# Cross-attention's first keys staged in DRAM half by half, its first queries copied directly, and VectorE's copy of transposed probabilities moved to the head of its slot

## The chip, the cores and the metric

The kernel runs on one core of a Trainium2 chip. The metric is the time of one execution in device microseconds (us). The median of three runs of the kernel before is 883.45 us (882.94 to 884.42). TensorE is called PE here, VectorE DVE, ScalarE ACT, GpSimd POOL and SyncE SP; SP issues nearly all DMAs.

## The reference

One decoder layer in float32 on 16 sequences of 128 tokens with 256 channels. Three blocks follow each other, each with a layer norm ahead of it and a residual behind it:

```
x = x + attn(layernorm(x))                 # 16 heads of 64 channels, no mask
x = x + xattn(layernorm(x), ctx, mask)     # 16 heads of 16 channels, keys and values from ctx
x = x + ffn(layernorm(x))                  # 8 experts of 512 hidden units

# xattn
Q, K, V = proj(q, Wq, bq), proj(ctx, Wk, bk), proj(ctx, Wv, bv)
scores = einsum('bhqd,bhkd->bhqk', Q, K) / sqrt(16)
probs  = softmax(where(mask, scores, -1e9))
out    = einsum('bhqk,bhkd->bhqd', probs, V) reshaped, times Wo.T, plus bo
```

The change touches cross-attention alone.

## The kernel before, in words

**Tiling.** The 2048 tokens go in four groups of 512 (four tiles of 128 tokens). A first phase (`ph` 0) does self-attention for the four groups, a second one (`ph` 1) cross-attention, a third one the experts. Phases and groups overlap: a group's work is cut into slots, and in each slot every engine does its part of several quads (a quad is four score matrices of 128 x 128, in one PSUM bank).

**Two halves of a number.** Products that need full float32 precision are made from a rounded part (`hi`, index 0) and the rest (`lo`, index 1). For queries and keys of cross-attention ACT writes the rounded part (`qk_evac`, L1056 for queries, L1067 for keys) and DVE the rest (`qk_low`, L1253 for queries, L1266 for keys). The semaphores `qk_hi` and `qk_lo` count them.

**The stacks of cross-attention.** A head has 16 channels, so one score matmul would use 16 of PE's 128 rows. The kernel therefore stacks three products on 96 partitions: in `KS` (keys) blocks of 32 partitions hold hi, lo, hi, and in `QS` (queries) hi, hi, lo. Within a block of 32 partitions the keys of two heads stand on 16 partitions each (index `h`), with zeros in the other head's place, set by POOL (`k_zero`). `u` counts pairs of heads, four in each of the two head halves `r`. The stacks are made by DMA, since partitions change: SP writes `KP` and `Q` into a DRAM tensor `stage` (L602, L610) and reads them back in the new order (L622 for keys, 16 partitions each, L632 for queries, 32 partitions each). In the timeline a DMA's source and goal have the names of the SBUF tensors: `KP`, `Q`, `KS` and `QS` all lie in `arena`.

**The first two pairs** of the first group and the first head half (`PAIRS_FIRST = 2`) take another way in the kernel before: SP copies them directly from SBUF to SBUF, twelve copies for the keys (L642, 32 KB each) and six for the queries (L650, 64 KB each). PE's first scores of cross-attention wait for these eighteen (`kq_first`); the other two pairs follow through DRAM and are awaited by the fifth slot's scores (`kq_in`).

**What sets the order.** Each engine's program is written out in order by the tables `PE_ORDER`, `ACT_ORDER`, `DVE_ORDER`, `POOL_ORDER`: in each slot the engine goes through a row of the table, and each entry has a lag in slots for phase 0 and for later phases. SP's order is the order of its code. An engine executes its program in order, and a wait on a semaphore holds up all that stands behind it on that engine. In a cross-attention slot, DVE takes the reciprocal of the row sums of the quad two slots back (`inverse`, L1294; POOL's product L1553 waits for it), and in every second slot it copies the transposed probabilities of the quad four slots back from PSUM to SBUF (`probs`, L1302; in the other slots ACT does that, L1111). PE's transposes (L811) all go into one PSUM bank, `T`, so those of the next quad wait for that copy; PE's product with the values (L839) reads what was copied. L791 and L803 are the scores of cross-attention, L791 the first matmul of a slot.

Of the kernel before, what the change touches and what calls it, by code (L numbers as in the profile page):

```python
# [3 lines left out]

# [3 lines left out]
F32 = mybir.dt.float32  # L9
# [37 lines left out]
def nth(count, ph, g, i):  # L47

    return count.credit + GROUPS * sum(count.per[:ph]) + g * count.per[ph] + i + 1
# [40 lines left out]


KQ_IN = 9 * 16
KQ_FIRST = 18 * 16
PAIRS_FIRST = 2
STAGED = 2 * 16


def build(nc, x, ctxT, mask, pieces, gateT, biases, rows, out):
    with ExitStack() as ctx:
# [6 lines left out]
        def sem(name):  # L106
            return ctx.enter_context(nc.semaphore(name))
# [152 lines left out]
        q_staged = [sem("q_staged0"), sem("q_staged1")]  # L260
        kq_in = [sem("kq_in0"), sem("kq_in1")]
        kq_first = sem("kq_first")
        sp_gate = sem("sp_gate")
        ng_done = sem("ng_done")
        pe_gate = sem("pe_gate")
# [215 lines left out]
        def acc_v(g, job):  # L481

            if opening(g) and job == 1:
# [30 lines left out]
             ("max", "quad", (0, 0)), ("residual", "residual", (4, 6)),  # L514
             ("v", "v_out", (0, 0)), ("xp", "xp_out", (0, 0)), ("qk", "qk_out", (0, 0)), ("stats", "stats", (0, 0)),
             ("aggr", "aggr", (0, 0)), ("norm", "norm", (0, 0))),
            (("inverse", "quad", (1, 2)), ("probs", "quad", (2, 4)), ("out", "quad", (3, 5)),
             ("v", "v_out", (0, 0)), ("max", "quad", (0, 0)), ("xt1", "xt1_out", (0, 0)),
             ("qk", "qk_out", (0, 0)), ("xt0", "xt0_out", (0, 0)), ("stats", "stats", (0, 0)),
             ("aggr", "aggr", (0, 0)), ("norm", "norm", (0, 0)), ("residual", "residual", (4, 6))),  # L520
# [29 lines left out]
        @block.sync  # L550
        def _(sp):
            def tokens(g):
                sp.dma_start(xs[:, TILES * g:TILES * (g + 1), :], x[g]).then_inc(x_in, 16)

            def context(g):
                sp.dma_start(craw[:, :].rearrange("p (k t) -> p k t", k=KD),
                             ctxT[g]).then_inc(c_in, 16)

            for t in range(2):
                sp.dma_start(xs[:, t:t + 1, :], x[0][:, t:t + 1, :]).then_inc(x_tile[t], 16)  # L560
            for i in range(4):
                sp.dma_start(wst[:, i, :], pieces[w_piece(i)]).then_inc(w_in[i], 16)
            for j in range(4, N1 + N2):

                weight_ready(sp, j - 4)
                sp.dma_start(wst[:, j % 4, :], pieces[w_piece(j)]).then_inc(w_in[j % 4], 16)
                if 6 <= j < 5 + GROUPS:
                    tokens(j - 5)
                if j == 10:
                    context(0)  # L570

            def experts(g):

                for j in range(4):
                    m = 4 * g + j
                    if isinstance(g, int) and m == EARLY:
                        sp.wait_ge(pv_ps, nth(SLOT_F2, 1, GROUPS - 1, QUADS - 1))
                    if not isinstance(g, int) or m >= EARLY:
                        sp.wait_ge(e_split, m - 3)
                    elif m >= 3:  # L580
                        sp.wait_ge(e_split, m - 2)
                    sp.dma_start(raw_expert(m) if isinstance(g, int) else wst[:, j, :],
                                 pieces[N1 + N2 + m]).then_inc(w_in[j], 16)

            def stack_free(g, r):

                if opening(g):
                    if r:
                        sp.wait_ge(oproj, nth(OPROJ, 0, GROUPS - 1, CHUNKS1 - 1))
                    else:  # L590
                        sp.wait_ge(k_zero, 2)
                        sp.wait_ge(qk_ps, nth(QK, 0, GROUPS - 1, 15))
                else:
                    sp.wait_ge(scores_ps, nth(SLOT, 1, g, 8 * r + 7 - QUADS))

            def stage_keys(g, r):

                sp.wait_ge(qk_lo, nth(QK_F1, 1, g, CROSS.index((r, 1))))
                if g > 0:
                    sp.wait_ge(kq_in[r], KQ_IN * g)  # L600
                for s in range(2):
                    sp.dma_start(stage[r, 0, s], KP[:, r, s, :].bitcast(F32)).then_inc(k_staged[r], 16)  # L602

            def stage_queries(g, r):

                sp.wait_ge(qk_lo, nth(QK_F1, 1, g, CROSS.index((r, 0))))
                if g > 0:
                    sp.wait_ge(kq_in[r], KQ_IN * g)
                for s in range(2):
                    sp.dma_start(stage[r, 1, s], Q[:, r, s, :].bitcast(F32)).then_inc(q_staged[r], 16)  # L610

            def stack_keys(g, r):

                us = slice(PAIRS_FIRST if g == r == 0 else 0, 4)
                if g == 0 and r == 1:
                    sp.wait_ge(k_zero, 4)
                else:
                    stack_free(g, r)
                sp.wait_ge(k_staged[r], STAGED * (g + 1))
                for i, s in enumerate((0, 1, 0)):  # L620
                    for h in range(2):
                        sp.dma_start(KS[32 * i + 16 * h:32 * i + 16 * h + 16, r, us, h, :].bitcast(F32),  # L622
                                     stage[r, 0, s].rearrange("(u h d) t -> h d u t", h=2, d=DH2)[h][:, us, :]
                                     ).then_inc(kq_in[r], 16)

            def stack_queries(g, r):

                us = slice(PAIRS_FIRST if g == r == 0 else 0, 4)
                stack_free(g, r)
                sp.wait_ge(q_staged[r], STAGED * (g + 1))  # L630
                for i, s in enumerate((0, 0, 1)):
                    sp.dma_start(QS[32 * i:32 * i + 32, r, us, :].bitcast(F32),  # L632
                                 stage[r, 1, s].rearrange("(u d) t -> d u t", d=32)[:, us, :]
                                 ).then_inc(kq_in[r], 16)

            def first_keys():

                for i, s in ((0, 0), (2, 0), (1, 1)):
                    sp.wait_ge((qk_hi, qk_lo)[s], nth((QK, QK_F1)[s], 1, 0, 0))
                    for u, h in itertools.product(range(PAIRS_FIRST), range(2)):  # L640
                        at, to = 32 * u + 16 * h, 32 * i + 16 * h
                        sp.dma_start(KS[to:to + 16, 0, u, h, :].bitcast(F32),  # L642
                                     KP[at:at + 16, 0, s, :].bitcast(F32)).then_inc(kq_first, 16)

            def first_queries():

                for i, s in ((0, 0), (1, 0), (2, 1)):
                    sp.wait_ge((qk_hi, qk_lo)[s], nth((QK, QK_F1)[s], 1, 0, 1))
                    for u in range(PAIRS_FIRST):
                        sp.dma_start(QS[32 * i:32 * i + 32, 0, u, :].bitcast(F32),  # L650
                                     Q[32 * u:32 * u + 32, 0, s, :].bitcast(F32)).then_inc(kq_first, 16)

            for g in range(GROUPS):
                if g + 1 < GROUPS:
                    sp.wait_ge(c_lo, nth(CTX, 1, g, 0))
                    context(g + 1)
                if g == 0:
                    stack_free(0, 0)
                    first_keys()
                    stage_keys(0, 0)  # L660
                    first_queries()
                    stage_queries(0, 0)
                    stack_keys(0, 0)
                    stack_queries(0, 0)
                    stage_queries(0, 1)
                    stage_keys(0, 1)
                    stack_keys(0, 1)
                    stack_queries(0, 1)
                else:
                    for r, is_key in CROSS:  # L670
                        (stage_keys if is_key else stage_queries)(g, r)
                        (stack_keys if is_key else stack_queries)(g, r)
            sp.wait_ge(c_lo, nth(CTX, 1, GROUPS - 1, 0))
            for g in range(4):
                experts(g)
            with sp.Fori(4, MCH // 4) as g:
                experts(g)
            for g in range(GROUPS):
                for j in range(2):

                    sp.wait_ge(fin, 2 * g + j + 1)
                    sp.dma_start(out[g][:, 2 * j:2 * j + 2, :], yo[:, 2 * j:2 * j + 2, :]).then_inc(out_dma, 16)
            sp.wait_ge(out_dma, GROUPS * 32)
# [3 lines left out]
        def _(pe):  # L687
# [89 lines left out]
            def scores(ph, g, n):  # L777
# [4 lines left out]
                if ph == 1 and g == 0 and n == 0:  # L782
                    pe.wait_ge(kq_first, KQ_FIRST)
                elif ph == 1 and n % 8 == (4 if g == 0 and n < 8 else 0):
                    pe.wait_ge(kq_in[n // 8], KQ_IN * (g + 1))
                if ph == 1 and n == 0 and opening(g):
                    pe.wait_ge(ready_v, 2)
                pe.wait_ge(exped, nth(SLOT_F2, ph, g, n - 2))
# [215 lines left out]
        def _(act):  # L1004
# [35 lines left out]
            def qk_evac(ph, g, job):  # L1040
# [6 lines left out]
                    act.wait_ge(ready_b, 2)  # L1047
                    act.wait_ge(ready, 3)
                if ph == 1 and g > 0:
                    act.wait_ge((k_staged if is_k else q_staged)[c], STAGED * g)  # L1050
                if ph == 1 and g == 0 and job == 2:
                    act.wait_ge(scores_ps, nth(SLOT, 0, GROUPS - 1, QUADS - 1))
                act.wait_ge(qk_ps, nth(QK, ph, g, job))
# [669 lines left out]
```

## Time and profile before

| | |
|---|---|
| median of three runs | 883.45 us |
| the profiled execution | 884.03 us |
| its span (first to last instruction) | 882.2 us |
| busy: PE, DVE, ACT, POOL | 847.1, 535.3, 599.7, 303.6 us |
| share of PE in the chain that ended last | 77% |
| mean granted clock of PE | 0.99 of full speed |

The span is what the profile sees; the profiled execution's own time holds 1.8 us more around it. Durations of instructions are from this one execution. "Granted clock" is the share of full speed at which the chip let PE run: 1.00 is 2.4 GHz, 0.50 is 1.2 GHz. A bracket behind a row of the timeline gives the idle time of the engine before this instruction and what ended it. A row with `xN` stands for N instructions in a run. Cross-attention begins on PE with the scores at about 333 us of the span and ends at about 505 us; the experts follow.

### The profile page before, as it was taken

The page shows a single profiled execution, that of the slowest core. Times are in us where ns is not written, and L with a number is a line of the kernel's source. Part 1 is how long each engine was busy: PE and PEld are TensorE (multiplying, and loading weights), DVE is VectorE, ACT ScalarE, POOL GpSimd, SP SyncE. Part 2 cuts the span into 40 slices and gives each one's busy share as a digit, 9 for nine tenths or more (in the row PEclk, how much of TensorE's full clock was granted, in tenths as well). Part 3 has the DMA queues.
Part 4 walks back from the last instruction along what each step waited for, and adds up shares of the span by engine and source line. Part 5 has one row for each costly group of instructions (what it writes and reads, how often), then busy time and mean ns, then how long its engine had stood idle before and what let it go on. Part 6 is the DMA issues. An engine that isn't in the chain of part 4 may idle for free.

```text
span 882.2 us, 17345 instructions
## 1 busy us (share of the span) xinstructions
PE 847.1 (96%) x6043; PEld 745.9 (85%) x6043; DVE 535.3 (61%) x1127; ACT 599.7 (68%) x1724; POOL 303.6 (34%) x350
## 2 busy tenths in 40 slices
PE   8999999999999987999998899999999999999998
PEld 7898989889998976676666689998999999999997
DVE  6898898888889866676667564554233322342223
ACT  6999888878887874878788657654544445444543
POOL 5575655445565665575665520000000000000000
PEclk9999999999999998999999899999999999999999
DMA  6210000000000018466574222300000000000000
GB/s 209 82 61 25 1 1 1 2 1 2 1 25 1 1 52 203 120 154 147 111 164 98 71 84 85 101 7 25 2 1 1 24 0 0 0 25 1 1 1 25
DMA packets 23086, 42.25 MB, mean 48 GB/s; under 512 B 3544, under 2 KB 4064, under 8 KB 23008
## 3 DMA queue, kind: packets, MB, share of 16 engines
q1 hardware_dynamic: 22128, 40.64, 17.2%
q8 instruction: 45, 0.74, 0.3%
q10 hardware_dynamic: 880, 0.60, 0.2%
q14 instruction: 33, 0.27, 0.1%
HBM read 29.96 MB, written 10.49 MB: 46 GB/s over the span
## 4 chain that ended last, share of the span: by engine, by line
PE 77%; DVE 9%; ACT 6%; POOL 3%; issue 2%; DMA 1%; SPq 1%; ACTq 0%; POOLq 0%
PE Y L691 26%; PE A L691 25%; PE S L691 15%; PE T L811 4%; ACT probs L1098 3%; PE O L828 2%; DVE arena L1260 2%; DVE nm L1289 1%; PE O L831 1%; POOL probs L1553 1%; PE S L791 1%; PE O L839 1%; POOL arena L1575 1%; DVE arena L1184 1%; DVE PT L1184 1%
## 5 line engine op out<-in xcount | busy, mean ns | idle before, releaser
L1184 DVE TENSOR_TENSOR PT<-probs,PT 128x512 fp32r<-128x512 f32 x128 | 89.7, 701 | 227.6 <-ACT PT L1164 227.6
L691 PEld LDWEIGHTS Y<-arena,PT 128*128 128x128 f32 x1536 | 199.9, 191 | 11.4 <-DVE PT L1184 1.4
L1098 ACT ACTIVATE probs<-S,nm 128x128 f32<-128x128 f32 x512 | 181.1, 370 | 38.0 <-DVE nm L1289 26.4
L691 PE MATMUL Y<-arena,PT 128*128 128x256 f32 x1536 | 203.9, 283 | 0.4
L1553 POOL TENSOR_TENSOR probs<-probs,rinv 128x512 f32<-128x512 f32 x128 | 133.3, 1042 | 157.9 <-DVE rinv L1294 157.8
L691 PE MATMUL A<-XT,arena 128*128 128x512 f32 x612 | 160.8, 397 | 1.3 <-DVE arena L1260 0.7
L1164 ACT ACTIVATE PT<-probs 128x512 fp32r<-128x512 f32 x128 | 80.8, 631 | 103.8 <-PE Y L691 103.4
L691 PEld LDWEIGHTS A<-XT,arena 128*128 128x128 f32 x612 | 107.8, 189 | 22.6 <-DVE arena L1260 3.9
L1289 DVE TENSOR_REDUCE nm<-S 128x4 f32<-128x512 f32 x128 | 87.9, 686 | 46.5 <-PE S L803 34.6
L1098 ACT ACTIVATION_READ_ACCUMULATOR probs<-S,nm 128x1 f32 x512 | 106.5, 208 | 0.0
L691 PE MATMUL S<-XT,arena 128*128 128x512 f32 x384 | 99.9, 395 | 0.0
L811 PE MATMUL T<-ident,probs 128*128 128x128 f32 x512 | 80.8, 281 | 7.2 <-DVE probs L1302 6.9
L691 PEld LDWEIGHTS S<-XT,arena 128*128 128x128 f32 x384 | 68.0, 189 | 11.5 <-issue 0.2
L691 PE MATMUL Y<-arena 128*128 128x256 f32 x480 | 71.7, 286 | 5.2 <-POOL arena L1575 5.2
L1312 DVE SCALAR_TENSOR_TENSOR oraw<-O,bias,opart 64x256 f32<-64x256 f32 x128 | 61.0, 477 | 18.5 <-ACT opart L1116 16.8
L811 PEld LDWEIGHTS T<-ident,probs 128*128 128x128 f32 x512 | 57.7, 143 | 14.4 <-issue 11.9
L691 PEld LDWEIGHTS Y<-arena 128*128 128x128 f32 x480 | 63.6, 193 | 7.0 <-POOL arena L1575 6.9
L1133 ACT ACTIVATE probs<-A,bias 128x512 f32<-128x512 f32 x64 | 43.7, 684 | 36.6 <-PE A L691 36.5
L1133 ACT ACTIVATE probs<-S,bias 128x512 f32<-128x512 f32 x64 | 43.7, 683 | 36.1 <-PE S L691 36.1
L1548 POOL TENSOR_TENSOR rstd<-ve,mhalf 128x4 f32<-128x4 f32 x12 | 12.6, 1047 | 156.9 <-DVE ve L1199 156.9
L1575 POOL TENSOR_TENSOR arena<-oraw,arena 128x256 fp32r<-128x256 f32 (+1 forms) x72 | 58.2, 809 | 5.2
L691 PEld LDWEIGHTS S<-arena 128*128 128x128 f32 x384 | 54.3, 189 | 5.7 <-DVE arena L1253 0.6
(137 smaller groups left out, 1378.6 us busy)
## 6 DMA issues: line engine op xcount, KB each, us to landing
wst<-in_pieces SPq DMA_DIRECT2D x43, 256.0 KB, 2.6
stage<-arena SPq DMA_DIRECT2D x32, 256.0 KB, 2.3
arena<-stage SPq DMA_DIRECT2D x45, 128.0 KB, 4.2
arena<-stage SPq DMA_DIRECT2D x21, 256.0 KB, 4.2
craw<-in_ctxT SPq DMA_DIRECT2D x4, 512.0 KB, 4.6
out<-craw SPq DMA_DIRECT2D x8, 256.0 KB, 2.3
xs<-in_x SPq DMA_DIRECT2D x3, 512.0 KB, 4.5
craw<-in_pieces SPq DMA_DIRECT2D x6, 256.0 KB, 2.8
```

The costliest lines, as they stand in the source:

```text
L691: mm = pe.matmul(acc, lhs[a], rhs[b], start=first and i == 0, stop=last and i == 2, skip_group_check=shared)
L811: mm = pe.transpose(T[:, u * P:(u + 1) * P], probs[:, n % 4, u * P:(u + 1) * P], ident[:, :])
L828: pe.matmul(O[:, u * P:(u + 1) * P], v4.rearrange("p s c -> p (s c)"), PT[:, n % 2, 0, u * P:(u + 1) * P], start=True, stop=False, skip_gr ...
L1098: last = act.activation(probs[:, n % 4, u * P:(u + 1) * P], S[n % 2][:, u * P:(u + 1) * P], ACT.Exp, bias=nm[:, n % 4, u:u + 1], accum_out ...
L1133: act.activation(probs[:, m % 4, :], H[m % 4][:, :], ACT.Gelu, bias=bias[:, B1 + m:B1 + m + 1]).then_inc(act_done, 1)
L1164: act.activation(PT[:, m % 2, 0, :], probs[:, m % 4, :], ACT.Copy).then_inc(h_hi, 1)
L1184: dve.tensor_tensor(out_, src, hi.bitcast(F32), ALU.subtract).then_inc(sem_, 1)
L1260: last = dve.scalar_tensor_tensor(K[rows_, c % 2, 1, :, h, :], bank[rows_, :].rearrange("p (b c) -> p b c", b=TILES), bias[rows_, BK1 + c: ...
L1289: dve.tensor_reduce(nm[:, n % 4, :], s3, axis=AX.X, op=ALU.max, negate=True).then_inc(maxed, 1)
L1312: last = dve.scalar_tensor_tensor(oraw[h * DH1:(h + 1) * DH1, n % 2, 0:256].rearrange("p (b c) -> p b c", b=2), o4[:, :, h, :], bias[0:DH1 ...
L1553: pool.tensor_tensor(p3, p3, rinv[:, n % 4, :].unsqueeze(2).to_broadcast([P, 4, P]), ALU.mult).then_inc(normed, 1)
L1575: pool.tensor_tensor(to[:, 1, :], raw, to[:, 0, :].bitcast(F32), ALU.subtract).then_inc(o_lo, 1)
```

## The change

On the way into cross-attention, the keys of the first group and first head half no longer go by direct copies for two pairs and through DRAM for the other two. All four pairs go through DRAM, with one staging write for each of the two parts: the rounded part is written as soon as ACT has made it (`first_keys(0)`), the rest when DVE has made it (`first_keys(1)`), each with a semaphore of its own (`k_first`). Six stacks for all four pairs follow (`first_stack`), and PE's first scores wait for these six and the six direct query copies, which stay and are spread between the others. The waits of later groups on the counts of `kq_in` and `k_staged` are set to the new numbers. ACT waits for `k_first` before it overwrites the first keys in group 1.

In DVE's table for cross-attention, the copy of transposed probabilities now stands ahead of the reciprocal.

```diff
-KQ_FIRST = 18 * 16
+KEYS_IN = 6 * 16
+KQ_FIRST = KEYS_IN + 6 * 16
 PAIRS_FIRST = 2
+def kq(r, g):
+
+    return KQ_IN * g - (KEYS_IN if r == 0 and g > 0 else 0)
...
+def keys_staged(r, g):
+
+    return STAGED * (g - (r == 0))
...
-            (("inverse", "quad", (1, 2)), ("probs", "quad", (2, 4)), ("out", "quad", (3, 5)),
+            (("probs", "quad", (2, 4)), ("inverse", "quad", (1, 2)), ("out", "quad", (3, 5)),
...
-            def first_keys():
-
-                for i, s in ((0, 0), (2, 0), (1, 1)):
-                    sp.wait_ge((qk_hi, qk_lo)[s], nth((QK, QK_F1)[s], 1, 0, 0))
-                    for u, h in itertools.product(range(PAIRS_FIRST), range(2)):
-                        at, to = 32 * u + 16 * h, 32 * i + 16 * h
-                        sp.dma_start(KS[to:to + 16, 0, u, h, :].bitcast(F32),
-                                     KP[at:at + 16, 0, s, :].bitcast(F32)).then_inc(kq_first, 16)
-
-            def first_queries():
-
-                for i, s in ((0, 0), (1, 0), (2, 1)):
-                    sp.wait_ge((qk_hi, qk_lo)[s], nth((QK, QK_F1)[s], 1, 0, 1))
-                    for u in range(PAIRS_FIRST):
-                        sp.dma_start(QS[32 * i:32 * i + 32, 0, u, :].bitcast(F32),
-                                     Q[32 * u:32 * u + 32, 0, s, :].bitcast(F32)).then_inc(kq_first, 16)
+            def first_keys(s):
+
+                sp.wait_ge((qk_hi, qk_lo)[s], nth((QK, QK_F1)[s], 1, 0, 0))
+                sp.dma_start(stage[0, 0, s], KP[:, 0, s, :].bitcast(F32)).then_inc(k_first[s], 16)
+
+            def first_stack(i, s):
+
+                sp.wait_ge(k_first[s], 16)
+                for h in range(2):
+                    sp.dma_start(KS[32 * i + 16 * h:32 * i + 16 * h + 16, 0, :, h, :].bitcast(F32),
+                                 stage[0, 0, s].rearrange("(u h d) t -> h d u t", h=2, d=DH2)[h]
+                                 ).then_inc(kq_first, 16)
+
+            def first_queries(i, s):
+
+                sp.wait_ge((qk_hi, qk_lo)[s], nth((QK, QK_F1)[s], 1, 0, 1))
+                for u in range(PAIRS_FIRST):
+                    sp.dma_start(QS[32 * i:32 * i + 32, 0, u, :].bitcast(F32),
+                                 Q[32 * u:32 * u + 32, 0, s, :].bitcast(F32)).then_inc(kq_first, 16)
...
                 if g == 0:
+                    first_keys(0)
                     stack_free(0, 0)
-                    first_keys()
-                    stage_keys(0, 0)
-                    first_queries()
+                    first_queries(0, 0)
+                    first_keys(1)
+                    first_queries(1, 0)
+                    first_stack(0, 0)
+                    first_stack(2, 0)
+                    first_stack(1, 1)
+                    first_queries(2, 1)
                     stage_queries(0, 0)
-                    stack_keys(0, 0)
                     stack_queries(0, 0)
                     stage_queries(0, 1)
                     stage_keys(0, 1)
...
-                    pe.wait_ge(kq_in[n // 8], KQ_IN * (g + 1))
+                    pe.wait_ge(kq_in[n // 8], kq(n // 8, g + 1))
...
-                    act.wait_ge((k_staged if is_k else q_staged)[c], STAGED * g)
+                    if is_k and c == 0 and g == 1:
+                        act.wait_ge(k_first[0], 16)
+                        act.wait_ge(k_first[1], 16)
+                    elif is_k:
+                        act.wait_ge(k_staged[c], keys_staged(c, g))
+                    else:
+                        act.wait_ge(q_staged[c], STAGED * g)
```

Where instructions move, first SP's program from the load of the second group's context (`craw`) to the first stacks of the second head half, in the kernel before:

```order
L556 DMA craw<-in_ctxT 128x1024
L642 DMA arena<-arena 16x512 x12
L602 DMA stage<-arena 128x512 x2
L650 DMA arena<-arena 32x512 x6
L610 DMA stage<-arena 128x512 x2
L622 DMA arena<-stage 16x2x512 x6
L632 DMA arena<-stage 32x2x512 x3
L610 DMA stage<-arena 128x512 x2
L602 DMA stage<-arena 128x512 x2
L622 DMA arena<-stage 16x4x512 x6
```

And the same stretch of SP's program in the changed kernel (L649 is `first_keys`, L655 `first_stack`, L663 `first_queries`):

```order
L567 DMA craw<-in_ctxT 128x1024
L649 DMA stage<-arena 128x512
L663 DMA arena<-arena 32x512 x2
L649 DMA stage<-arena 128x512
L663 DMA arena<-arena 32x512 x2
L655 DMA arena<-stage 16x4x512 x6
L663 DMA arena<-arena 32x512 x2
L621 DMA stage<-arena 128x512 x2
L642 DMA arena<-stage 32x2x512 x3
L621 DMA stage<-arena 128x512 x2
L613 DMA stage<-arena 128x512 x2
L632 DMA arena<-stage 16x4x512 x6
```

The twelve small key copies and the six half stacks are gone; six full stacks and two single staging writes stand in front of the last two query copies.

DVE's program at one of the first cross-attention slots with a copy, in the kernel before (L1332 adds a residual, L1196 and L1199 belong to the next layer norm):

```order
L1332 TENSOR_TENSOR xs<-Y,xs 128x512
L1196 BN_AGGR mv<-st 128x2 x4
L1199 TENSOR_SCALAR ve<-mv 128x4
L1294 RECIPROCAL rinv<-rsum 128x4
L1302 COPY probs<-T 128x512
L1289 TENSOR_REDUCE nm<-S 128x4
```

And the same place of DVE's program in the changed kernel:

```order
L1355 TENSOR_TENSOR xs<-Y,xs 128x512
L1219 BN_AGGR mv<-st 128x2 x4
L1222 TENSOR_SCALAR ve<-mv 128x4
L1325 COPY probs<-T 128x512
L1317 RECIPROCAL rinv<-rsum 128x4
L1312 TENSOR_REDUCE nm<-S 128x4
```

Copy and reciprocal change places, here and in 30 more slots; in the last of the 32 slots with a copy no reciprocal is left to pass. The programs of PE, ACT and POOL keep their order.

## Rows read from the trace of the kernel before

**Rows 1.** The page's shares of the chain that ended last, by engine.
```profile
PE 77%; DVE 9%; ACT 6%; POOL 3%; issue 2%; DMA 1%; SPq 1%; ACTq 0%; POOLq 0%
```

**Rows 2.** Chain of waits, 317 to 345 us: start us, us, what.
```profile
330.98 2.05 DMA arena<-arena
```

**Rows 3.** Timeline of several engines, 317 to 358 us: start us, us, engine line.
```profile
318.58 7.54 SPq L642 DMA_DIRECT2D arena<-arena  x12
319.02 0.69 ACT L1056 ACTIVATE arena<-A,bias 128x512 fp32r<-128x512 f32 x1 [0.54 <-PE A L691]
320.34 0.74 DVE L1266 SCALAR_TENSOR_TENSOR arena<-A,bias,arena 128x512 fp32r<-128x512 f32 x1
326.59 1.70 PE L691 MATMUL A<-arena,CT 128*128 128x256 f32 x12
327.88 3.69 SPq L650 DMA_DIRECT2D arena<-arena  x6
333.17 0.77 PE L791 MATMUL S<-dropped,identr 128*128 128x512 f32 x1 [4.89 <-DMA arena<-arena]
335.44 2.40 PE L691 MATMUL A<-arena,CT 128*128 128x256 f32 x12
341.88 2.66 SPq L622 DMA_DIRECT2D arena<-stage  x6
350.55 0.48 PE L691 MATMUL A<-arena 128*128 128x512 f32 x1 [1.03 <-issue]
357.78 0.50 PE L791 MATMUL S<-dropped,identr 128*128 128x512 f32 x1
```

**Rows 4.** Landings (us) of single DMAs: issued 359.01, 341.88, 344.11, 346.23, 347.09, 373.57.
```profile
stage<-arena SPq DMA_DIRECT2D x1, 256.0 KB, 2.0
arena<-stage SPq DMA_DIRECT2D x1, 128.0 KB, 2.9
arena<-stage SPq DMA_DIRECT2D x1, 128.0 KB, 5.3
arena<-stage SPq DMA_DIRECT2D x1, 256.0 KB, 5.6
arena<-stage SPq DMA_DIRECT2D x1, 256.0 KB, 6.1
stage<-arena SPq DMA_DIRECT2D x1, 256.0 KB, 3.9
```

**Rows 5.** Issues of staging writes: duration in ns, min/median/max.
```profile
L602 SPq DMA_DIRECT2D stage<-arena x16: 338/432/1194, 326.2 to 464.1; - x16
```

**Rows 6.** Stretches: us, PE, PEld, DVE, ACT, POOL busy, PE clock, DMA share, GB/s.
```profile
328.30:330.40 2.10, 0.00 (x0) 0.00 (x0) 0.00 (x0) 1.11 (x3) 2.10 (x2) 1.00 0.73 241
330.40:337.20 6.80, 4.03 (x18) 3.97 (x19) 2.72 (x6) 1.50 (x8) 1.24 (x3) 0.50 0.64 187
350.90:354.30 3.40, 3.40 (x19) 2.29 (x18) 2.64 (x7) 0.85 (x5) 2.08 (x2) 0.50 0.72 213
```

**Rows 7.** Waits, 340 to 505 us: total us, times, longest.
```profile
POOL probs L1553 <- DVE rinv L1294: 49.2, 41, 3.1
PE T L811 <- DVE probs L1302: 6.9, 10, 1.8
```

**Rows 8.** Timeline of one even slot, 368 to 372 us.
```profile
368.43 0.17 DVE L1294 RECIPROCAL rinv<-rsum 128x4 f32<-128x4 f32 x1
368.51 0.66 DVE L1302 COPY probs<-T 128x512 f32<-128x512 f32 x1
368.68 1.04 POOL L1553 TENSOR_TENSOR probs<-probs,rinv 128x512 f32<-128x512 f32 x1 [2.55 <-DVE rinv L1294]
369.09 0.74 DVE L1321 TENSOR_SCALAR oraw<-O,bias 128x512 f32<-128x512 f32 x1
369.32 0.63 PE L811 MATMUL T<-ident,probs 128*128 128x128 f32 x4 [0.31 <-DVE probs L1302]
371.61 0.27 PE L811 MATMUL T<-ident,probs 128*128 128x128 f32 x1
```

More of the change, by code:

```diff
@@ L3 @@
 from contextlib import ExitStack
-import itertools
 import concourse.bass as bass
@@ L262, in build @@
         kq_first = sem("kq_first")
+        k_first = [sem("k_first_hi"), sem("k_first_lo")]
         sp_gate = sem("sp_gate")
@@ L599, in stage_keys @@
                 if g > 0:
-                    sp.wait_ge(kq_in[r], KQ_IN * g)
+                    sp.wait_ge(kq_in[r], kq(r, g))
                 for s in range(2):
@@ L607, in stage_queries @@
                 if g > 0:
-                    sp.wait_ge(kq_in[r], KQ_IN * g)
+                    sp.wait_ge(kq_in[r], kq(r, g))
                 for s in range(2):
@@ L612, in stack_keys @@
             def stack_keys(g, r):
-                us = slice(PAIRS_FIRST if g == r == 0 else 0, 4)
                 if g == 0 and r == 1:
@@ L618, in stack_keys @@
                     stack_free(g, r)
-                sp.wait_ge(k_staged[r], STAGED * (g + 1))
+                sp.wait_ge(k_staged[r], keys_staged(r, g + 1))
                 for i, s in enumerate((0, 1, 0)):
                     for h in range(2):
-                        sp.dma_start(KS[32 * i + 16 * h:32 * i + 16 * h + 16, r, us, h, :].bitcast(F32),
-                                     stage[r, 0, s].rearrange("(u h d) t -> h d u t", h=2, d=DH2)[h][:, us, :]
+                        sp.dma_start(KS[32 * i + 16 * h:32 * i + 16 * h + 16, r, :, h, :].bitcast(F32),
+                                     stage[r, 0, s].rearrange("(u h d) t -> h d u t", h=2, d=DH2)[h]
                                      ).then_inc(kq_in[r], 16)
```

## The prediction

> **What bounds the kernel now.** I read the page first: TensorE (PE) is on 77% of the chain that ended last [rows 1]. So time is won only where PE stands still, or where something else carries the chain for a stretch. The change touches two places, so I read those two stretches next.
>
> *The way into cross-attention.* The reader should see a chain that runs through the DMA queue for a while. The last six direct copies of the queries are issued one behind the other, the last one's landing takes 2.05 us, and the first scores start on PE after it [rows 2]. The timeline shows why that is late. SP begins to issue twelve direct key copies at 318.58 and needs 7.54 us for them. Then come two writes of the staging tensor and only then the six query copies, from 327.88 on [rows 3]. The data were there much earlier: the rounded query half is ready at 319.02 + 0.69 = 319.71, the low key half at 320.34 + 0.74 = 321.08 [rows 3]. PE has run out of other work at 326.59 + 1.70 = 328.29 and waits 4.89 us for the DMA. SP's issuing is the bound of this stretch: 3.69/6 = 0.62 us for each direct copy of 64 KB, and 7.54/12 = 0.63 us for each of half that size [rows 3].
>
> The wait has a second price. The granted clock falls to half 2.1 us after PE went idle, and PE then works 4.0 us at half clock; the same twelve matmuls take 2.40 us there against 1.70 us before the wait [rows 3, 6]. Four microseconds of full PE at half clock are two lost.
>
> *The slots of cross-attention.* PE's transposes waited for VectorE's (DVE's) copy of the transposed probabilities 10 times, 6.9 us in all; GpSimd (POOL) waited for DVE's reciprocal 49.2 us [rows 7].
>
> **The change, part by part.**
>
> *Keys through DRAM, queries direct.* Twelve key copies go (7.54 us of SP), as do the later second half of the key stacks (six DMAs) and its staging behind the first keys. In their place SP issues, ahead of the first scores: one staging write of the rounded key half, two direct query copies, one staging write of the low half, two direct copies, six stacks of 128 KB read from DRAM, two direct copies. I walk the queue with the durations of before.
> - The rounded keys' write goes out at 318.58, as the first key copy did. A lone write of that size landed after 2.0 us [rows 4], so it is in DRAM by 320.6, before its reader comes. Its cost is hidden behind the work that PE has until 328.29.
> - Two query copies from 319.8 to 321.0, hidden in SP's wait for the low key half (321.08). The low half's write goes out at about 321.2 and takes some 0.45 us: six stacks took 2.66 us to issue, 0.45 us each, and I take the same step for a write [rows 3].
> - Two more query copies, 2 x 0.62: the first stack is issued at about 322.9. The low half has landed (323.2 to 323.6) when its stack comes, four stacks later.
> - Six stacks, then two query copies. Here SP is no longer the bound: in the trace the stacks of the other head half went out 0.45 us apart, yet the first, issued at 341.88, landed after 2.9 us and the last, issued at 344.11, after 5.3 us. From the first issue to the last landing that is 7.53 us, and each stack adds (349.41 - 344.78)/5 = 0.93 us [rows 4]. So the last stack lands at 322.9 + 7.5 = 330.4.
> - The two last query copies are queued behind the stacks. That such queueing happens shows in a staging write issued at 373.57 behind reads: it landed after 3.9 us, not 2.0 [rows 4]. The query reads took 353.19 - 351.83 = 1.36 us for 256 KB at such a time, so 64 KB adds 0.34 us, twice 0.7. All has landed at 331.1, and PE starts at about 331.2 in place of 333.17: **-2.0 us**.
>
> The bounds of this term: if the stacks landed at the query reads' rate (0.68 us for 128 KB) and the direct copies passed beside them, the last would land at 322.9 + 2.9 + 5 x 0.68 = 329.2, a gain of 3.9. If two staging writes met a slow issue such as the 1.19 us one against the usual 0.43 (0.76 more each) [rows 5], PE would start at 332.7, a gain of 0.5. I take 2.0, because the stacks are the same DMAs as those in rows 4.
>
> One page speaks against this part. In the rows, stacks of sixteen partitions land 0.93 us apart, 141 GB/s [rows 4]. The Trainium skill, SBUF — State Buffer, section "Door 1: The DMA port swizzle", says that a DMA's rate goes with the SBUF ports that its partitions reach, and gives sixteen partitions about 109 GB/s. By that figure a stack would take 1.2 us (an estimate from that page), and the gain of this term would shrink to 0.6. The two halves of a stack alternate between different partitions here, and the rows are faster than the rule.
>
> *The clock.* With a gap of 331.2 - 328.3 = 2.9 us the clock still falls at 330.4, since PE will have been idle for 2.1 us by then. The low stretch after the gap of 4.9 us lasted 6.8 us; another one, 350.9 to 354.3, lasted 3.4 us [rows 6]. If the new one is of the short kind, it ends at 333.8, and PE works 2.6 us at half clock in place of 4.0: half the difference, **-0.7**. Bounds: the clock does not fall at all (-2.0), or stays low until 337.2 though PE is back at 331.2 (6.0 us at half, +1.0).
>
> *What comes later in the queue.* The second query pairs and the other head half's stacks are issued after all this. In the trace the last of those lands at 353.19 [rows 4], and the scores that read them begin at 357.78 [rows 3]: 4.6 us to spare. Twelve issues fewer stand ahead of them, so they come no later. The new waits on SP hold back only these DMAs, and ScalarE's new waits at the second group look at writes that landed long before: nothing. If that cover were gone, each microsecond of late stacks would cost one.
>
> *DVE's order.* In 31 of 32 even slots the copy passes the reciprocal. The reciprocal holds the copy up by 368.51 - 368.43 = 0.08 us, and the copy will hold the reciprocal up by about 0.58 us, which is the copy's step to the next instruction, 369.09 - 368.51 [rows 8]. The first is worth something where PE waits for the copy directly. A wait of that kind is the 0.31 us of the transposes at 369.32 [rows 8]; of the 10 I take four to lie on the chain: 4 x 0.08 = **-0.3**, bounds 0 and, with all ten, -0.8. The second is hidden by the slack between POOL's product and the transposes that read it: POOL's product of 368.68 ends at 369.72, and its transposes start at 371.61, 1.9 us later [rows 8]. Where DVE stood waiting for ScalarE's exponentials, the copy now fills the wait; I cost that at nothing, since such a wait lies off PE.
>
> The sum: -2.0 - 0.7 - 0.3 = -3.0. The profiled execution took 884.03 us, so 881.0; the median of the runs is 0.58 lower, 883.45 us, and I forecast 880.4 us for it.
>
> **The rivals.**
> - *No fall of the clock.* The gap is 2.9 us, and the clock held for 2.1 us of the old one; stacks that land 0.8 us earlier are enough. Then -2.0 - 2.0 - 0.3 = -4.3: 879.1 us. Against it: a gap of 1.03 us, ended at 350.55, already stands ahead of the fall at 350.9 [rows 3, 6].
> - *Slower stacks.* The first stacks land as far apart as the query reads of rows 4, 1.36 us in place of 0.93: 322.9 + 2.9 + 5 x 1.36 + 0.7 = 333.3, PE starts 0.2 later than before with the old clock loss, and with 0.3 from DVE it is 883.4 us. For it: staging writes and direct copies go on beside these stacks. Against it: the stacks of rows 4 had query reads behind them and kept their step. The port rule above points the same way, less far.
> - *Taken back.* PE starts earlier and then waits longer at the other head half's stacks. Only 0.3 is left: 883.1 us. Against it: the 4.6 us to spare.
> - *Reciprocal late, slower.* POOL's product starts 0.58 us later in even slots, and the transposes behind it wait. Six slots that pay in full (3.5 us) eat the whole gain; with 16 of 32 it is +9.3 - 3.0 = +6.3, 889.7 us. For it: POOL's 49.2 us behind the reciprocal. Against it: the 1.9 us of slack, which only a slot with POOL already late would lack.
>
> **How the numbers follow.** Forecast 0.50 (its own range 879.3 to 881.8), no fall 0.20, slower stacks 0.13, taken back 0.10, reciprocal 0.07. About 0.2% (1.8 us) is what a measurement of this kernel can tell from no change, so faster means below 881.7. Faster: 0.50 x 0.88 + 0.20 + 0.01 of the slower stacks = 0.65. Slower: the reciprocal and 0.01 of the slower stacks = 0.08. The rest, 0.27, is the same. The range: from 878.2, where early stacks and an unfallen clock come partly together, to 883.4, which takes in the slower stacks and what is taken back, and leaves out the reciprocal.
>
> **What would show it.** In the timeline after: first stack issue near 322.9 and first scores near 331.2, with PE's wait for the DMA near 2.9 us. If PE starts before 330.4 and no slice of the clock is low, the first rival holds; stacks landing 1.2 us apart show the second. PE's waits for the copy should fall by some 0.08 us each, not vanish. POOL's wait for the reciprocal should grow by up to 0.58 us per even slot while PE shows no new wait for POOL; new waits of the transposes for POOL's product would prove me wrong on the sign.

## The result

The changed kernel takes 880.22 us (median of six runs, 879.43 to 882.22); the kernel before took 884.07 us beside it (six runs). The ratio is 0.9962, with a 95% interval of 0.9949 to 0.9975: 3.4 us faster, with room from 2.2 to 4.5. The forecast was 880.4 us.

The profiled execution of the changed kernel is the slowest of its six runs (882.22 us, span 880.4, mean granted clock 0.992; the four of 879.43 to 880.34 us had 0.994 to 0.996). In it PE's work ahead of the way in starts 0.49 us later than in the trace of before (the twelve matmuls at 327.08, not 326.59), in code that the change does not touch. I take these 0.49 us off wherever I compare times of the two traces, and call what is left the lead. The shares on the page stay as they were, in the row that answers to [rows 1]; this row cannot show a gain of 0.4%.

```profile
PE 77%; DVE 9%; ACT 6%; POOL 3%; issue 3%; DMA 1%; SPq 1%; ACTq 0%; POOLq 0%
```

The timeline of the changed kernel on the way in, SP's issues and PE; it answers to [rows 3]:

```profile
319.00 0.33 SPq L649 DMA_DIRECT2D stage<-arena  x1
320.30 1.23 SPq L663 DMA_DIRECT2D arena<-arena  x2
321.61 0.55 SPq L649 DMA_DIRECT2D stage<-arena  x1
322.20 1.14 SPq L663 DMA_DIRECT2D arena<-arena  x2
323.38 2.93 SPq L655 DMA_DIRECT2D arena<-stage  x6
326.36 1.15 SPq L663 DMA_DIRECT2D arena<-arena  x2
327.08 1.70 PE L708 MATMUL A<-arena,CT 128*128 128x256 f32 x12
331.77 0.47 PE L808 MATMUL S<-dropped,identr 128*128 128x512 f32 x1 [2.99 <-DMA arena<-arena]
```

The reader should see two things. SP has issued everything by 327.5, but PE still waits 2.99 us, to 331.77. And the last stacks and the two query copies behind them are on their way for over four microseconds each. The landings of single DMAs show it: the first stack (issued 323.38), the last stack (325.89) and the last two query copies (326.36 and 326.91), the rows that answer to [rows 4]:

```profile
arena<-stage SPq DMA_DIRECT2D x1, 128.0 KB, 3.1
arena<-stage SPq DMA_DIRECT2D x1, 128.0 KB, 4.9
arena<-arena SPq DMA_DIRECT2D x1, 64.0 KB, 4.6
arena<-arena SPq DMA_DIRECT2D x1, 64.0 KB, 4.7
```

Where the lead grows is read from the starts of the first score matmul of each slot (L791 before, L808 after). Three of these rows in the changed kernel, slots 1, 8 and 58:

```profile
336.99 0.48 PE L808 MATMUL S<-dropped,identr 128*128 128x512 f32 x1
...
354.72 0.50 PE L808 MATMUL S<-dropped,identr 128*128 128x512 f32 x1
...
478.64 0.47 PE L808 MATMUL S<-dropped,identr 128*128 128x512 f32 x1 [0.41 <-ACT probs L1121]
```

In the kernel before, slot 8 starts at 357.78 [rows 3], and slots 1 and 58 here:

```profile
338.70 0.48 PE L791 MATMUL S<-dropped,identr 128*128 128x512 f32 x1
...
482.05 0.47 PE L791 MATMUL S<-dropped,identr 128*128 128x512 f32 x1 [0.41 <-ACT probs L1098]
```

For slot 1 the lead is 338.70 - (336.99 - 0.49) = 2.20 us, for slot 58 it is 482.05 - (478.64 - 0.49) = 3.90 us. The same for all kernels of this study, each with the shift of its own twelve matmuls taken off (0.73, 0.66, 0.35, 0.44, 0.18 and 0.52 us in the order of the experiments):

| lead in us at slot | 0 | 1 | 5 | 8 | 16 | 58 |
|---|---|---|---|---|---|---|
| changed kernel | 1.89 | 2.20 | 2.27 | 3.55 | 3.68 | 3.90 |
| way in only | 2.37 | 3.56 | 3.56 | 2.31 | 2.30 | 2.29 |
| VectorE's order only | -0.17 | -0.23 | -0.16 | 1.12 | 0.97 | 1.16 |
| half stacks | 3.57 | 4.76 | 4.83 | 6.11 | 6.24 | 6.44 |
| bridge | 2.26 | 3.45 | 3.52 | 4.81 | 4.94 | 5.13 |
| reciprocal last | 2.26 | 2.58 | 2.63 | 2.29 | 1.34 | -5.96 |
| half stacks, ScalarE's queue | 4.70 | 5.89 | 5.96 | 7.24 | 5.99 | 6.17 |

Three kinds of step stand in this table. The lead at slot 0 is the earlier landing. The steps of 1.2 to 1.3 us between slots 0 and 1 and between 5 and 8 come and go with low stretches of the clock. The slow growth from slot 8 to 58, about 0.33 us, stands in those kernels that have VectorE's new order and no new wait.

The step between slots 5 and 8 has a second companion. The five kernels with VectorE's new order and the reciprocal right behind the copy all gain 1.28 or 1.29 us there, VectorE's order alone among them, with the old way in; their clock stays at 1.00. The two kernels with the old order have a low stretch there: the kernel before from 350.9, the way in alone from 347.0. Whether the order is the cause is not shown. PE's two waits ahead of that place are 1.12 and 1.03 us in the kernel before and 1.05 and 1.09 us in the changed one, the same in sum, and each kernel has one trace.

The stretches of PE's clock in the changed kernel (the column ahead of the last two is the granted clock, 1.00 is 2.4 GHz), which answer to [rows 6]:

```profile
328.80:332.70 3.90, 0.93 (x7) 0.92 (x8) 0.19 (x1) 1.10 (x3) 2.47 (x2) 1.00 0.78 189
332.70:336.10 3.40, 3.40 (x20) 3.40 (x18) 2.81 (x6) 1.50 (x8) 1.65 (x3) 0.50 0.57 185
350.40:354.80 4.40, 4.40 (x46) 3.06 (x38) 2.79 (x7) 3.74 (x18) 2.32 (x3) 1.00 0.29 108
486.30:496.50 10.20, 9.75 (x55) 7.37 (x55) 5.18 (x11) 5.71 (x26) 7.76 (x8) 0.50 0.16 49
```

The clock fell only after PE had started again; the low stretch that the kernel before has from 350.9 to 354.3 is gone; but at the end of cross-attention a low stretch lasts 10.2 us, where before there was this one of 6.8:

```profile
484.00:490.80 6.80, 6.27 (x34) 4.26 (x34) 4.77 (x10) 5.32 (x22) 3.21 (x4) 0.50 0.34 96
```

This long one takes back 1.6 us of the 3.90 before the end: the spans differ by 1.8 us, 2.3 with the shift.

### The profile page after: what moved, and what is told of

Read it like the earlier page. It is cut to its first block, busy times and chain, and to the rows that moved or that the text cites. A ratio compares the mean times of both kernels' runs of the same rounds, so it can differ in the third digit from the quotient of the medians.

```text
span 880.4 us, 17332 instructions
## 1 busy us (share of the span) xinstructions
PE 847.0 (96%) x6043; PEld 745.9 (85%) x6043; DVE 536.1 (61%) x1127; ACT 599.8 (68%) x1724; POOL 303.3 (34%) x350
## 4 chain that ended last, share of the span: by engine, by line
PE 77%; DVE 9%; ACT 6%; POOL 3%; issue 3%; DMA 1%; SPq 1%; ACTq 0%; POOLq 0%
PE Y L708 26%; PE A L708 25%; PE S L708 15%; PE T L828 4%; ACT probs L1121 3%; PE O L845 2%; DVE arena L1283 2%; DVE nm L1312 1%; POOL probs L1576 1%; PE O L848 1%; PE O L856 1%; PE S L808 1%; POOL arena L1598 1%; DVE arena L1207 1%; DVE PT L1207 1%
## 5 line engine op out<-in xcount | busy, mean ns | idle before, releaser
L1598 POOL TENSOR_TENSOR arena<-oraw,arena 128x256 fp32r<-128x256 f32 (+1 forms) x72 | 58.3, 810 | 5.2
```

Source lines behind the costliest of these rows:

```text
L1598: pool.tensor_tensor(to[:, 1, :], raw, to[:, 0, :].bitcast(F32), ALU.subtract).then_inc(o_lo, 1)
```

## The experiments

**The way in alone: VectorE's order put back in the changed kernel.**

```diff
-            (("probs", "quad", (2, 4)), ("inverse", "quad", (1, 2)), ("out", "quad", (3, 5)),
+            (("inverse", "quad", (1, 2)), ("probs", "quad", (2, 4)), ("out", "quad", (3, 5)),
```

> The changed kernel with VectorE's old order (reciprocal ahead of the copy). Theory: the way in makes nearly all of the gain, so 0.3 us above the changed kernel, 880.5, and 2.7 to 3.6 below the kernel before; first scores start as in the changed kernel, PE waits about 3.0 us for the DMA. Rival (the order of VectorE makes the gain): close to the kernel before, 883 or more.

Measured: 881.21 us beside 883.68 of the kernel before, ratio 0.9965 (0.9952 to 0.9978). The theory stands: the way in makes nearly all of the gain, 3.1 us by the ratio where both parts make 3.4; by the medians alone it stands 1.0 us above the changed kernel, not 0.3. PE's wait was 2.51 us. One thing was not expected: with nearly the same gap the clock did not fall behind it at all, but only at 347.0. The stretches of this kernel:

```profile
331.60:347.00 15.40, 11.73 (x90) 9.93 (x90) 11.75 (x27) 9.48 (x42) 9.87 (x12) 1.00 0.75 183
347.00:353.80 6.80, 6.09 (x25) 4.37 (x25) 4.59 (x10) 2.20 (x12) 3.68 (x4) 0.50 0.40 114
```

So its lead is 3.56 us at slot 1, better than the changed kernel's 2.20, and 2.31 at slot 8, worse than 3.55. From slot 8 to 58 it does not grow (2.31 to 2.29).

**VectorE's order alone, in the kernel before.**

```diff
-            (("inverse", "quad", (1, 2)), ("probs", "quad", (2, 4)), ("out", "quad", (3, 5)),
+            (("probs", "quad", (2, 4)), ("inverse", "quad", (1, 2)), ("out", "quad", (3, 5)),
```

> The kernel before with VectorE's new order alone. Theory: 0.3 us below the kernel before (0 to 0.8), no new wait of PE's transposes for GpSimd's product, GpSimd's total wait for the reciprocal up by at most 2 us. Rival (VectorE makes the gain): 2 to 4 us below. Rival (the late reciprocal costs): above the kernel before by 1 us or more.

Measured: 883.64 us beside 883.68, ratio 0.9994 (0.9985 to 1.0003): 0.5 us faster by the ratio, with room from 1.3 faster to 0.3 slower, which is not told from no change. The table shows more: in the four kernels with the new order and no new wait behind slot 8 (the changed one, half stacks, bridge, and ScalarE's queue from slot 16 on) the lead grows by 0.35, 0.33, 0.32 and 0.18 us to slot 58; with the old order, in the way in alone, it does not grow. This kernel itself gains 0.04 us from slot 8 to 58, since at slot 16 a wait of 0.19 us for the second group's stacks takes 0.26 of the lead back. The 1.28 us between slots 5 and 8 stand in its trace as well; 0.44 us of lead are left at the end of the span, near what the ratio gives. The waits of this kernel between 340 and 505 us:

```profile
POOL probs L1553 <- DVE rinv L1294: 50.1, 33, 3.4
PE T L811 <- DVE probs L1302: 6.1, 9, 1.7
```

GpSimd's wait for the reciprocal is 0.9 us above [rows 7], and no wait of the transposes for GpSimd's product has come up. The rivals fall: no cost of 1 us from the late reciprocal, and no gain of 2 us or more from the order.

**Half stacks: only the pairs that the first scores need.**

```diff
-    return KQ_IN * g - (KEYS_IN if r == 0 and g > 0 else 0)
+    return KQ_IN * g
...
-                sp.wait_ge(k_staged[r], keys_staged(r, g + 1))
+                us = slice(PAIRS_FIRST if g == r == 0 else 0, 4)
+                if g > 0 or r > 0:
+                    sp.wait_ge(k_staged[r], keys_staged(r, g + 1))
...
+                us = slice(0, PAIRS_FIRST)
                 for h in range(2):
-                    sp.dma_start(KS[32 * i + 16 * h:32 * i + 16 * h + 16, 0, :, h, :].bitcast(F32),
-                                 stage[0, 0, s].rearrange("(u h d) t -> h d u t", h=2, d=DH2)[h]
+                    sp.dma_start(KS[32 * i + 16 * h:32 * i + 16 * h + 16, 0, us, h, :].bitcast(F32),
+                                 stage[0, 0, s].rearrange("(u h d) t -> h d u t", h=2, d=DH2)[h][:, us, :]
                                  ).then_inc(kq_first, 16)
...
                     stage_queries(0, 0)
+                    stack_keys(0, 0)
                     stack_queries(0, 0)
```

(`stack_keys(0, 0)` brings the other two pairs, as in the kernel before; its copies take the same slice `us`.)

> The changed kernel, but ahead of the first scores the six stacks carry only the two pairs that these scores need (64 KB each); the other two pairs follow in six more stacks behind the queries' staging. Theory (the six full stacks are bound by the DMA engines, 0.9 us each, and the query copies queue behind them): stacks land about 0.45 us apart and none later than 3 us after its issue, PE's wait falls from 3.0 to under 0.8 us, first scores 2.3 us earlier than in the changed kernel, no fall of the clock there; 2 to 3 us below the changed kernel. Rival (SP's issuing bounds it, or the round trip through DRAM): first scores within 0.5 us of the changed kernel, time the same.

Measured: 877.91 us beside 883.68, ratio 0.9939 (0.9920 to 0.9957), 2.3 us below the changed kernel by the medians; the intervals of the two ratios overlap by 0.0008. SP's issues and PE's restart in this kernel:

```profile
323.25 2.92 SPq L658 DMA_DIRECT2D arena<-stage  x6
326.20 2.19 SPq L666 DMA_DIRECT2D arena<-arena  x2
...
329.95 0.47 PE L812 MATMUL S<-dropped,identr 128*128 128x512 f32 x1 [1.32 <-DMA arena<-arena]
```

The landings of its first and last stack and of its last query copy (issued 323.25, 325.74 and 327.80):

```profile
arena<-stage SPq DMA_DIRECT2D x1, 64.0 KB, 2.3
arena<-stage SPq DMA_DIRECT2D x1, 64.0 KB, 2.9
arena<-arena SPq DMA_DIRECT2D x1, 64.0 KB, 2.0
```

The stacks' issues are as in the changed kernel, a stack carries half the bytes, and most of the backlog is gone: 2.9 us for the last stack in place of 4.9, 2.0 for the last query copy in place of 4.7. That is the bound of the changed kernel's way in: neither SP nor the way through DRAM, but how much the stacks carry. (Bytes and number of rows moved were halved together; the run does not tell them apart.) The expectation for this run missed in part: the stacks landed (328.64 - 325.55)/5 = 0.62 us apart, not 0.45; the first scores came 1.7 us earlier than in the changed kernel (3.57 against 1.89 of lead), not 2.3; and PE's wait is 1.32 us, not under 0.8, because one of the last two query copies took SP 1.6 us to issue (2.19 for the two), as the last experiment confirms. The clock stayed at 1.00 behind the gap, and the lead grows by 1.19 us from slot 0 to 1.

**Bridge: nine matmuls in the gap.** Their results are overwritten by the first scores.

```diff
+BRIDGE = 9
...
                 if ph == 1 and g == 0 and n == 0:
+                    pe.wait_ge(exped, nth(SLOT_F2, ph, g, n - 2))
+                    keep_busy(BRIDGE)
                     pe.wait_ge(kq_first, KQ_FIRST)
```

> The changed kernel with nine matmuls of ones into a free bank on PE in the gap ahead of the first scores (2.5 us of work whose result is overwritten). Theory (the gap's second price is the clock, which falls after it): the granted clock stays at 1.00 from 328 to 340, first scores start at the same time, the eleven matmuls' stretch behind them shrinks by about 1 us, and the time is 0.3 to 1.5 us below the changed kernel. Rival (the clock there costs nothing on the chain): time the same within 0.3 us. If the nine matmuls last longer than the wait, first scores start later by the excess.

Measured: 879.41 us beside 883.68, ratio 0.9947 (0.9933 to 0.9962); 0.8 us below the changed kernel by the medians, with intervals that overlap. In the stretches of this kernel the clock stays at full speed through the gap and behind it:

```profile
328.80:331.30 2.50, 2.02 (x9) 1.31 (x7) 0.00 (x0) 1.08 (x2) 2.44 (x2) 1.00 0.98 270
331.40:337.00 5.60, 5.25 (x42) 4.86 (x42) 3.85 (x8) 2.98 (x11) 2.88 (x3) 1.00 0.58 203
```

The lead grows by 1.19 us from slot 0 to 1, to the hundredth what the half stacks, the way in alone and the last experiment have, which had no fall there either. So the kernel before paid 1.2 us on its chain for its 4.0 us of work at half clock. That the bridge makes the whole kernel faster is not shown, as the intervals overlap; what it does to the clock in the gap stands in its rows.

**The reciprocal behind the row maximum.**

```diff
-            (("probs", "quad", (2, 4)), ("inverse", "quad", (1, 2)), ("out", "quad", (3, 5)),
-             ("v", "v_out", (0, 0)), ("max", "quad", (0, 0)), ("xt1", "xt1_out", (0, 0)),
+            (("probs", "quad", (2, 4)), ("out", "quad", (3, 5)),
+             ("v", "v_out", (0, 0)), ("max", "quad", (0, 0)), ("inverse", "quad", (1, 2)), ("xt1", "xt1_out", (0, 0)),
```

> The changed kernel with the reciprocal moved further back on VectorE, behind the row maximum of its slot. Theory: the slack behind GpSimd's product is about 1.3 us after the change; the maximum waits for the slot's own scores, so the reciprocal comes 0.7 to 2.5 us later, the slack is used up in many slots, PE's transposes get waits for GpSimd's product and the time rises by 5 us or more above the changed kernel. Rival (the reciprocal's place hardly matters): within 1 us of the changed kernel.

Measured: 891.0 us beside 883.7, ratio 1.0076 (1.0052 to 1.0099), 10.8 us above the changed kernel by the medians. The time went as expected, the way there did not. Its waits:

```profile
POOL probs L1576 <- DVE rinv L1317: 63.2, 48, 4.3
PEld Y L708 <- POOL arena L1598: 10.3, 8, 1.6
PE Y L708 <- POOL arena L1598: 8.5, 7, 1.4
...
PEld T L828 <- POOL probs L1576: 1.8, 5, 0.4
```

The transposes hardly wait for GpSimd's product (1.8 us on the weight load). More of the waits have come to the output projection, which waits for the split of the output (L1598) that GpSimd does behind that product, 8.5 us where the changed kernel has 3.9; and PE was at half clock in six stretches that begin between 331 and 492 us, where the changed kernel has two. One such wait, at full clock, costs the lead 0.94 us between slots 14 and 15:

```profile
372.26 0.98 PE L708 MATMUL Y<-arena 128*128 128x256 f32 x6 [1.11 <-POOL arena L1598]
```

How much of the 10.8 us are the waits and how much the clock, the run does not tell.

**Half stacks with the last two query copies on ScalarE's queue.**

```diff
-                    first_queries(2, 1)
                     stage_queries(0, 0)
...
+                if ph == 1 and opening(g) and n == 9:
+                    act.wait_ge(qk_lo, nth(QK_F1, 1, 0, 1))
+                    for u in range(PAIRS_FIRST):
+                        act.dma_start(QS[64:96, 0, u, :].bitcast(F32),
+                                      Q[32 * u:32 * u + 32, 0, 1, :].bitcast(F32)).then_inc(kq_first, 16)
```

> The kernel of the half stacks, with its last two query copies issued by ScalarE's queue two slots before the end of the way in, in place of SP's. Theory (with half stacks SP's issuing is the bound again, the last two copies stood 2.2 us behind the stacks): PE's wait falls from 1.3 to under 0.4 us, first scores about 1 us earlier, 0.6 to 1.2 us below the half stacks, some 876.9. Rival (the stacks themselves are last): first scores unchanged, time the same. Rival (issuing holds ScalarE up on the chain): first scores earlier but the time 0.5 us or more above the half stacks.

Measured: 877.11 us beside 883.7, ratio 0.9931 (0.9911 to 0.9951). PE's wait falls from 1.32 to 0.20 us, as expected, and the first scores come 1.13 us earlier than with the half stacks alone (4.70 against 3.57):

```profile
328.99 0.47 PE L811 MATMUL S<-dropped,identr 128*128 128x512 f32 x1 [0.20 <-DMA arena<-stage]
...
371.82 0.47 PE L811 MATMUL S<-dropped,identr 128*128 128x512 f32 x1 [1.31 <-DMA arena<-stage]
```

But in this execution the second row gives it back: at slot 16 the second group's scores wait 1.31 us for their stacks. A staging write ahead of them, issued at 362.13, landed after 4.4 us; why, is open. It is the rival "taken back", one group later than I had put it. This is the fastest kernel by the median, but its interval covers the half stacks' 0.9939.

## Why the prediction was right, and where a step missed

- **SP's queue and the landings: the path was right.** With the 0.49 us taken off: first stack issued at 322.89 (predicted 322.9), last stack landed at 325.89 + 4.9 - 0.49 = 330.3 (330.4), all landed at 326.91 + 4.7 - 0.49 = 331.1 (331.1), PE at 331.28 (331.2). The term is 1.89 us, predicted 2.0; the first stack took 3.1 us (2.9), the stacks landed 0.86 us apart (0.93) and the query copies added 0.82 (0.7), small misses that balance. The same way in gave 2.26 to 2.37 us in three other traces (bridge, reciprocal last, way in alone), where the last stack landed after 4.4 to 4.5 us. What carried the term was the reading of [rows 4]: landings that grow from issue to issue mean a backlog, and who comes later stands behind it. The half stacks confirm it from the other side.
- **The port rule.** In these rows the stacks landed (330.79 - 326.48)/5 = 0.86 us apart, 152 GB/s. The Trainium skill's figure for sixteen partitions (SBUF — State Buffer, "Door 1: The DMA port swizzle"), about 109 GB/s, would have made it 1.2 us, an estimate from that page; the trace was faster, and the measurement decides. No run changed which partitions a stack reaches.
- **The clock: the step that missed.** I took "the clock still falls at 330.4", a low stretch to 333.8 and a gain of 0.7 us, from two lost. The fall came 1.8 us later (332.7 less 0.49, against 330.4), after PE's restart; between slots 0 and 1 the gain was 0.31 us (2.20 - 1.89). The size was wrong too: the old stretch of 4.0 us cost the chain 1.2 us, as four kernels without a fall there show, not 2.0. Part of the difference is that PE at full clock then waits 0.35 us for VectorE at 334.75 in the way in alone, a wait that the kernel before does not have; the rest is open. And I had not counted the other stretches: the one at 350.9 went (1.28 us gained in slots 5 to 8), the one at the end of cross-attention grew from 6.8 to 10.2 us (1.6 us lost by the end). In the profiled execution 1.89 + 0.31 + 0.07 + 1.28 + 0.35 - 1.64 make the 2.3 us that are left, of 3.0 forecast. How these stretches lay in the other runs no trace shows. That the median, 880.22, lies beside the forecast of 880.4 is therefore in part luck: the way in was forecast, the sum of the clock's stretches was not.
- **VectorE's order: mechanism and size of the waits right, its company with the clock not foreseen.** PE's waits for the copy were to fall by some 0.08 us each. Eight of the ten fell by 0.06 to 0.07, one of 0.25 vanished, one stayed. The first of them, before and after:

```profile
347.87 0.63 PE L811 MATMUL T<-ident,probs 128*128 128x128 f32 x4 [1.12 <-DVE probs L1302]
346.09 0.63 PE L828 MATMUL T<-ident,probs 128*128 128x128 f32 x4 [1.05 <-DVE probs L1325]
```

  The sum still went from 6.9 to 7.2 us, ten times each, because a new wait of 1.14 us came up at the end, where the kernel before was already at half clock and PE did not wait:

```profile
485.70 0.63 PE L828 MATMUL T<-ident,probs 128*128 128x128 f32 x4 [1.14 <-DVE probs L1325]
```

  In the two kernels VectorE's order alone and half stacks, without this new wait, the sum fell to 6.1 us. The slot that answers to [rows 8], with its wait down from 0.31 to 0.25:

```profile
365.30 0.68 DVE L1325 COPY probs<-T 128x512 f32<-128x512 f32 x1
365.90 0.17 DVE L1317 RECIPROCAL rinv<-rsum 128x4 f32<-128x4 f32 x1
366.13 0.63 PE L828 MATMUL T<-ident,probs 128*128 128x128 f32 x4 [0.25 <-DVE probs L1325]
366.14 1.04 POOL L1576 TENSOR_TENSOR probs<-probs,rinv 128x512 f32<-128x512 f32 x1 [2.81 <-DVE rinv L1317]
```

  From slot 8 on the lead takes eight steps up of 0.06 to 0.07 us and three back, 0.35 us in all, where 0.3 was predicted. The 1.28 us between slots 5 and 8, which came with the new order in five traces, were in no term; the run with the order alone, 0.5 us with room up to 1.3, neither shows nor excludes that they belong to it.
- **The slack of the reciprocal: right for this change.** GpSimd's wait for it rose from 49.2 to 50.8 us, and in the waits between 340 and 505 us no transposes wait for the product. Where the slack ends, the rival's road was not the one I named: it leads over GpSimd's next work, the split of the output.
- **Later stacks: right.** The first group's second head half had time to spare, as the lead of 3.55 us at slot 8 shows; the margin that is thin lies one group later, at slot 16: 0.19 us of waiting with VectorE's order alone, 1.31 us in the last experiment.

## What to carry to other kernels

When landings grow from one DMA to the next while the issues keep their step, the bytes are the bound and no longer the queue: then send first only the bytes that the next consumer needs, which here took 2.3 us off the median of the kernel that issues fewer DMAs with all of them. A low-clock stretch is priced on the chain, by the same instructions with and without it, and not by PE's busy time; and such stretches elsewhere can come, go or change length with a change that moves work by a few microseconds, so one profiled execution must not be taken for the effect. A copy and a short instruction ahead of it are worth swapping when the consumer of the copy is on the chain and that of the other has slack, but the gain is the short one's step.

## What had not been expected of the hardware

- Gaps of PE of nearly the same length are answered differently: with a wait of 2.99 us the granted clock fell at 332.7 in the changed kernel, 0.9 us after PE was back; with 2.62 us (reciprocal last) it fell at 331.3, 0.2 us after; with 2.51 us (the way in alone) not before 347.0. Nine matmuls of no use in the gap kept it at 1.00 there.
- In each trace one issue of SP that begins between 326.2 and 328.2 us takes far longer than its like, 1.2 to 1.7 us: a staging write of 1.19 us before [rows 5], one of the two staging writes from 327.55 on in the changed kernel (2.26 us for both), one of two query copies in the half stacks (2.19 us for both). It is at nearly the same time and not at the same DMA; its cause is open.
